# One ring of three PSUM banks for row scores and small results in causal attention, with each key block's products issued behind its score matmuls

## The edit

The two banks `ps_s` and the bank `ps_misc` become one ring of three banks `ps_r`. Row scores and small results take its places in the order in which they are issued, and each waits for the reader of the result three places before. In a block all four score matmuls and all row-score units now come first, alternating; then both kinds of products of the block two before, back to back; then the block's small result. "max" of the second half moves from block 0 to block 1 and "weight" from block 1 to block 2. The first output projections and transposes behind the last step use the ring too.

```diff
-            MISC = {0: ("max", 1), 1: ("weight", 1), 5: ("max", 0), 8: ("weight", 0), 9: ("behind", 1), 10: ("behind", 0)}
+            MISC = {1: ("max", 1), 2: ("weight", 1), 5: ("max", 0), 8: ("weight", 0), 9: ("behind", 1), 10: ("behind", 0)}
...
-            ps_s = [ps(f"ps_s{i}", [P, HALF], F32) for i in range(2)]
+            ps_r = [ps(f"ps_r{i}", [P, HALF], F32) for i in range(R_BANKS)]
...
-            ps_misc = ps("ps_misc", [P, HALF], F32)
...
+            RESULTS = []
+            for n in range(-1, STEPS):
+                for blk in range(NBLK):
+                    if 0 <= n < STEPS - 1:
+                        RESULTS += [("rows", n + 1, u) for u in UNITS_OF[blk]]
+                    if blk in MISC and (n >= 0 if blk < 3 else n < STEPS - 1):
+                        RESULTS.append((n,) + MISC[blk])
+            PLACE = {key: k for k, key in enumerate(RESULTS)}
...
+                def await_bank(k):
+                    if k < R_BANKS:
+                        return
+                    old = RESULTS[k - R_BANKS]
+                    if old[0] == "rows":
+                        pe.wait_ge(unit_read, NU * old[1] + old[2] + 1)
+                    else:
+                        pe.wait_ge(misc_read, misc_no(old[0], old[1:]) + 1)
...
                         def next_unit():
                             if units:
                                 u = units.pop(0)
-                                wait(pe, unit_read, NU * (n + 1) + u - 1)
-                                row_scores(pe, ps_s[u % 2], n + 1, u)
+                                await_bank(PLACE["rows", n + 1, u])
+                                row_scores(pe, result_bank(("rows", n + 1, u)), n + 1, u)
 
                         if n >= 0:
-                            transposed_scores(n, blk, 0)
-                            next_unit()
-                            transposed_scores(n, blk, 1)
-                            products(NBLK * n + blk - LAG, sums=False)
-                            next_unit()
-                            transposed_scores(n, blk, 2)
-                            products(NBLK * n + blk - LAG, sums=True)
-                            next_unit()
-                            transposed_scores(n, blk, 3)
-                        if blk in MISC and (n >= 0 if blk < 2 else n < STEPS - 1):
-                            misc(n, MISC[blk])
+                            for h in range(GH):
+                                transposed_scores(n, blk, h)
+                                if h < GH - 1:
+                                    next_unit()
                         while units:
                             next_unit()
+                        if n >= 0:
+                            products(NBLK * n + blk - LAG, sums=False)
+                            products(NBLK * n + blk - LAG, sums=True)
+                        if blk in MISC and (n >= 0 if blk < 3 else n < STEPS - 1):
+                            misc(n, MISC[blk])
```

More of the change, by code:

```diff
@@ L893, in adaln_block @@
             SQ = 32
+            R_BANKS = 3
             def first_query(blk):
@@ L971, in misc_no, with result_bank, first_bank @@
                 return NMISC * n + (NMISC - 2) + MISC_AT[key]
+            RESULTS = []
[6 more added lines that the diff above has]
+            PLACE = {key: k for k, key in enumerate(RESULTS)}
+            def result_bank(key):
+                return ps_r[PLACE[key] % R_BANKS]
+            def first_bank(k):
+                return ps_r[(len(RESULTS) + k) % R_BANKS]
             def rest_no(n, half):
@@ L1152, in misc @@
                     what, half = key
-                    wait(pe, misc_read, misc_no(n, key))
+                    await_bank(PLACE[(n,) + key])
+                    bank = result_bank((n,) + key)
                     if what == "max":
@@ L1156, in misc @@
                         for t in range(SHORT):
-                            ins = pe.transpose(ps_misc[0:NPART * GH, t * P:(t + 1) * P], nbias[:, t].rearrange("p z h -> p (z h)").bitcast(F32), ident[:])
+                            ins = pe.transpose(bank[0:NPART * GH, t * P:(t + 1) * P], nbias[:, t].rearrange("p z h -> p (z h)").bitcast(F32), ident[:])
                     elif what == "weight":
-                        ins = pe.matmul(ps_misc[:], pick_r[:], cT[:], start=True, stop=True)
+                        pe.wait_ge(misc_read, misc_no(n, ("max", half)) + 1)
+                        ins = pe.matmul(bank[:], pick_r[:], cT[:], start=True, stop=True)
                     else:
@@ L1163, in misc @@
                         for t in range(SHORT):
-                            ins = pe.matmul(ps_misc[:, t * P:(t + 1) * P], v_sb[(n + 1) % 2][:, half * SHORT + t, :], behind[:], start=True, stop=True)
+                            ins = pe.matmul(bank[:, t * P:(t + 1) * P], v_sb[(n + 1) % 2][:, half * SHORT + t, :], behind[:], start=True, stop=True)
                     ins.then_inc(misc_done, 1)
@@ L1168, in first_project @@
                     pe.wait_ge(first_attn_in, (a + 1) * 2 * DMA)
-                    if a < 2:
-                        pe.wait_ge(unit_read, NU * STEPS)
+                    if a < R_BANKS:
+                        await_bank(len(RESULTS) + a)
                     else:
-                        pe.wait_ge(first_freed, a - 1)
+                        pe.wait_ge(first_freed, a - R_BANKS + 1)
                     terms = [(g, x, y) for g in range(NG) for x, y in ((0, 0), (0, 1), (1, 0))]
                     for z, (g, x, y) in enumerate(terms):
-                        ins = pe.matmul(ps_s[a % 2][:], first_attn[x][:, g, :], woT[y][:, g, :], start=(z == 0), stop=(z == len(terms) - 1))
+                        ins = pe.matmul(first_bank(a)[:], first_attn[x][:, g, :], woT[y][:, g, :], start=(z == 0), stop=(z == len(terms) - 1))
                     ins.then_inc(first_filled, 1)
@@ L1179, in first_turn @@
                     pe.wait_ge(xhat_done, 4)
-                    pe.wait_ge(first_freed, 4 + p - 1)
+                    pe.wait_ge(first_freed, 4 + p - R_BANKS + 1)
                     for a in range(4):
-                        ins = pe.transpose(ps_s[p % 2][:, a * P:(a + 1) * P], xhat[:, a, TURNS[p] * P:(TURNS[p] + 1) * P], ident[:])
+                        ins = pe.transpose(first_bank(4 + p)[:, a * P:(a + 1) * P], xhat[:, a, TURNS[p] * P:(TURNS[p] + 1) * P], ident[:])
                     ins.then_inc(first_filled, 1)
@@ L1227, in misc @@
                     act.wait_ge(misc_done, misc_no(n, key) + 1)
+                    bank = result_bank((n,) + key)
                     if what == "max":
                         wait(act, max_loaded[1 - half], (n + 1) * NPART * DMA)
-                        act.activation(cT[:], ps_misc[0:NPART * GH, :], ACT.Copy).then_inc(misc_read, 1)
+                        act.activation(cT[:], bank[0:NPART * GH, :], ACT.Copy).then_inc(misc_read, 1)
                         act.wait_ge(misc_read, misc_no(n, key) + 1)
@@ L1240, in misc @@
                             act.wait_ge(ones_done, 2 * GH)
-                        ins = act.activation(e0[:], ps_misc[:], ACT.Exp)
+                        ins = act.activation(e0[:], bank[:], ACT.Exp)
                     else:
@@ L1251, in misc @@
                                 act.wait_ge(table_done, 3)
-                            ins = act.activation(vbehind[:, tile * P:(tile + 1) * P], ps_misc[:, t * P:(t + 1) * P], ACT.Identity,
+                            ins = act.activation(vbehind[:, tile * P:(tile + 1) * P], bank[:, t * P:(t + 1) * P], ACT.Identity,
                                                  bias=vbehind[:, (tile + 1) * P:(tile + 1) * P + 1])
@@ L1279, in _ @@
                     act.wait_ge(h_full, p + 1)
-                    act.activation(h_part[0][:, TURNS[p], :], ps_s[p % 2][:], ACT.Copy).then_inc(h_hi, 1)
+                    act.activation(h_part[0][:, TURNS[p], :], first_bank(4 + p)[:], ACT.Copy).then_inc(h_hi, 1)
                 high_attention(STEPS - 1, 1)
@@ L1315, in first_residual @@
                     wait(dve, x1_done, a)
-                    dve.tensor_tensor(first_yg[:], ps_s[a % 2][:], first_gate[:], ALU.mult).then_inc(first_freed, 1)
+                    dve.tensor_tensor(first_yg[:], first_bank(a)[:], first_gate[:], ALU.mult).then_inc(first_freed, 1)
                     dve.wait_ge(first_freed, a + 1)
@@ L1327, in first_hidden_full @@
                     dve.wait_ge(first_filled, 4 + p + 1)
-                    dve.tensor_scalar(ps_s[p % 2][:], ps_s[p % 2][:], modT[:, CB, k, 0:1], modT[:, SB, k, 0:1], ALU.mult, ALU.add).then_inc(h_full, 1)
+                    dve.tensor_scalar(first_bank(4 + p)[:], first_bank(4 + p)[:], modT[:, CB, k, 0:1], modT[:, SB, k, 0:1], ALU.mult, ALU.add).then_inc(h_full, 1)
                 def first_hidden_low(p):
@@ L1332, in first_hidden_low @@
                     dve.wait_ge(h_hi, p + 1)
```

(4 more changed lines are left out.)

## The program it belongs to

```python
def attn(x, Wq, Wk, Wv, Wo):              # x: 4 x 1024 x 512, 16 heads of 32
    q, k, v = (x @ W for W in (Wq, Wk, Wv))          # split by heads
    scores = einsum('bthd,bshd->bhts', q, k)
    scores = scores * tril(ones)          # masked scores are 0, not -inf
    p = softmax(scores / sqrt(1024))
    return einsum('bhts,bshd->bthd', p, v) @ Wo

h = layernorm(x) * (1 + ca) + sa
x = x + ga * attn(h)
h = layernorm(x) * (1 + cb) + sb
x = x + gb * ffn(h)                       # weights unpacked from 4 bits
```

## Where the time went without the edit

| what | value |
|---|---|
| time, median of 3 runs | 1959.35 us (1957.12 to 1966.18) |
| profiled execution: its own time / its span | 1962.62 us / 1960.9 us |
| TensorE (PE) busy in 460 to 1100 us | 95 to 96%, granted clock 1.00 |
| VectorE (DVE) and ScalarE (ACT) busy there | 71 to 72% and 55 to 56% |
| one attention step, "max" of block 0 to that of the next step (684.27 to 732.84 us) | 48.57 us |
| products of one block, one of the two kinds, start to the next matmul's start: 512, 384, 256, 128 columns | 1.00, 0.78, 0.57, 0.36 us |
| PE idle before the first product, until VectorE had read `ps_o` (480 to 1280 us) | 10.0 us in 13 waits |
| PE idle before row scores, until VectorE had read a bank (same stretch) | 9.3 us in 26 waits |

### Profiler output for the unedited kernel

The page is one execution under the profiler, slowest core; times in us unless marked ns, Lnnn a source line. Parts: engine busy times, 40 slices in busy tenths (PEclk is TensorE's granted clock), DMA queues, the critical chain, the costliest instruction groups (busy, mean ns, idle before and its releaser), DMA issues. The chain is left out here.

```text
span 1960.9 us, 30500 instructions
## 1 busy us (share of the span) xinstructions
PE 1809.4 (92%) x9562; PEld 1178.1 (60%) x9562; DVE 1238.5 (63%) x2664; ACT 898.8 (46%) x1742; POOL 795.5 (41%) x724
## 2 busy tenths in 40 slices
PE   7999999699999999999999986989798979898986
PEld 6787787544444444444444444868586858686775
DVE  6645678457777777777777634565556565656664
ACT  2222322255555555555555533444444444444553
POOL 3100000223333333333333323666566656665765
PEclk9999999799999999999999987999899989999998
DMA  7556646724444444444444224111111111112000
GB/s 273 186 194 220 220 169 205 189 71 116 114 115 114 114 115 114 106 108 107 108 107 107 76 62 124 44 60 33 51 44 60 33 59 36 60 33 64 7 22 22
DMA packets 156335, 199.13 MB, mean 102 GB/s; under 512 B 14195, under 2 KB 80755, under 8 KB 155647
## 3 DMA queue, kind: packets, MB, share of 16 engines
q1 hardware_dynamic: 155646, 196.48, 35.3%
q10 hardware_dynamic: 512, 0.53, 0.1%
HBM read 117.78 MB, written 78.66 MB: 100 GB/s over the span
## 5 line engine op out<-in xcount | busy, mean ns | idle before, releaser
L1271 ACT ACTIVATE probsT<-ps_st 128x512 f32<-128x512 f32 (+3 forms) x768 | 347.8, 493 | 344.9 <-PE ps_st L1125 299.9
L1665 PE MATMUL bank<-h_part,guT 128*128 128x512 f32 x1408 | 399.5, 407 | 46.1 <-ACT acc L1743 14.3
L1858 DVE SCALAR_TENSOR_TENSOR acc<-bank,gsc,acc 128x512 f32<-128x512 f32 x352 | 263.8, 749 | 221.6 <-ACT acc L1743 144.4
L1665 PEld LDWEIGHTS bank<-h_part,guT 128*128 128x128 f32 x1408 | 270.1, 195 | 122.6 <-DVE acc L1858 22.2
L187 DVE CUSTOM_DVE_ANT_0 ps_s<-ps_s,lower 128x128 f32<-128x128 f32 (+1 forms) x480 | 230.6, 509 | 157.4 <-PE ps_s L174 154.3
L1674 PE MATMUL ps_y<-dnT,act_part 128*128 128x512 f32 x1056 | 309.6, 407 | 18.0 <-POOL act_part L1593 8.3
L174 PE MATMUL ps_s<-kstack,qstack 96*128 96x512 f32 (+1 forms) x720 | 280.8, 419 | 13.5 <-DVE mx L190 6.3
L1600 POOL TENSOR_TENSOR acc<-acc,second 128x512 f32<-128x512 f32 x176 | 231.6, 1322 | 151.6 <-DVE acc L1858 148.9
L174 PEld LDWEIGHTS ps_s<-kstack,qstack 96*128 96x128 f32 x720 | 129.8, 190 | 259.4 <-DVE mx L187 115.7
L1125 PE MATMUL ps_st<-qstack,kstack 98*128 98x512 f32 (+2 forms) x768 | 267.6, 365 | 6.0 <-ACT probsT L1271 4.7
L1674 PEld LDWEIGHTS ps_y<-dnT,act_part 128*128 128x128 f32 x1056 | 204.5, 196 | 72.2 <-POOL act_part L1593 11.7
(11 more groups left out here) (155 smaller groups left out, 2013.2 us busy)
## 6 DMA issues: line engine op xcount, KB each, us to landing
qstack<-q_hi SPq DMA_DIRECT2D x64, 256.0 KB, 4.5
kstack<-k_hi SPq DMA_DIRECT2D x64, 256.0 KB, 5.8
xh<-in_L_attn_x_dram SPq DMA_DIRECT2D x32, 256.0 KB, 4.2
q_hi<-qk_out SPq DMA_DIRECT2D x32, 256.0 KB, 2.3
q_lo<-qk_out SPq DMA_DIRECT2D x32, 256.0 KB, 2.7
k_hi<-qk_out SPq DMA_DIRECT2D x32, 256.0 KB, 2.0
k_lo<-qk_out SPq DMA_DIRECT2D x32, 256.0 KB, 2.4
v_rows<-v_out SPq DMA_DIRECT2D x32, 256.0 KB, 2.0
```

What stands on the lines that cost most here:

```text
L1271: act.activation(probsT[blk % RING][:, h, at:HALF], ps_st[u % RING][:, at:HALF], ACT.Exp).then_inc(exp_done, 1)
L1665: ins = pe.matmul(span.bank(unit)[:], guT[:, g, o:o + P], h_part[y][:, g, :], start=(y == 0), stop=(y == 1))
L1858: dve.scalar_tensor_tensor(out=a, in0=span.bank(unit)[:], scalar=gsc[:, o:o + 1], in1=a, op0=ALU.mult, op1=ALU.add).then_inc(dve_freed, 1)
```

## On the chip

Change in run time: -2.4%.

The changed kernel takes 1914.41 us (median of 4 runs, 1912.76 to 1917.82) beside 1962.76 us for the kernel before in the same comparison: a ratio of 0.9756, 95% interval 0.9722 to 0.9791, or 48 us less. The profiled execution took 1912.76 us, its span is 1911.0 us, 49.9 us shorter than the span before.

A forecast was written before the change was run, and what follows sets the result against it. TensorE, busy 95 to 96%, bounds attention: 36.7 us dense, 4.1 switches, 6.1 new waits, 0.7 others make 47.6 us a step, 1.0 less; 15 us over 15 steps plus some 4 us give 1941 us, between 1912 and 1972.

The forecast's parts named there:

- its sum: Attention step on TensorE: dense work, switches, new waits and other waits make 47.6 us, 1.0 less than now.
- The saved switch: Attention, TensorE: going between scores and products costs about 0.34 us; a block has two now, one afterwards; 4.1 us a step.
- The waits behind small results: Attention, a block's fourth score: waits of 1.6, 1.6, 1.25 and 1.15 us, 0.25 behind each "weight"; 6.1 us a step.
- the wait for the read-out: Attention, TensorE: together with waits for a bank 19 us in all, which should mostly go.
- The 4 us forecast for the last step: Last attention step, which has no row scores: saves some 4 us.
- dense work: Attention, TensorE: a step's matmuls at the measured distances between starts take 36.7 us.
- other waits: Attention step: waits besides the new ones, perhaps 0.7 us.
- The way to a slower kernel that the forecast named: Attention blocks 2 and 6: VectorE's 3.1 us holds the ring; 2 us more a step, 1971 us; slower had 0.25.

## Review

### Why the prediction was right in direction and wrong in size

The forecast was 1941 us, 18 us less than before; the kernel took 1914.41 us, 48 us less and nearly on the bottom edge of the range.

**The main cause of the measured outcome is two gains that the forecast left out or priced too low, and only then the one that it argued.** One ring over the three banks, which gives row scores a third one, gave some 20 us: with the loop's code at the same place, the kernel before takes 1942.55 us and the kernel with the ring alone, in the old order, 1922.75 us. The place of the feed-forward loop's code gave some 15 us: 60 waits that are already fulfilled (30 instructions), put into the kernel before and nothing else, took it from 1957.05 to 1942.55 us. The new order on top of the ring gave another 8 us, 1922.75 to 1914.41 us. These make 43 of the 48 us: the kernel before took 1957.05 us beside those two runs and 1962.76 us beside the changed kernel, and the 5.7 us between are scatter of the same kernel.

**The step of the forecast that failed first: its sum ended with attention.** It added 15 us for 15 steps and 4 us for the last one, and took the rest of the kernel as unchanged. The feed-forward stage, whose source is the same, fell from 768.58 to 753.15 us. Before, TensorE waited 2.01 and 2.16 us right behind the turn of its loop for nothing that the profile lists, while two instruction loads were under way, and a step with a turn took 5.9 us longer than the same step after the change; the stage had 30 instruction loads on one queue, then 12. With 226 idle instructions more ahead of the loop, 256 together with the change's 30, the changed kernel had the two waits again (2.32 and 2.04 us), the 30 loads and 769.59 us for the stage. With 64 instructions more than the change it had neither, so not every shift matters; which places are bad stays open.

The Trainium skill ("Runtime: NRT & Kernel Launch", section "Instruction fetch mechanics") says that a taken branch whose target is not in the current window forces a load of the target before execution goes on, and that TensorE's instruction memory is 128 KiB, refilled in 16 KiB blocks of 256 instructions. The waits behind the turn, the packets of about 16 KB and the return of the waits after 256 instructions agree. The changed kernel turns its loop without any load (none from 1346 to 1747 us), so a turn is not always paid.

**The saved switch was read rightly and is worth little net.** The forecast took 0.34 us for a switch between scores and products, 4.1 us a step. Afterwards both products of 512 columns take 1.86 us together where two separate ones took 2.00 us, and scores run at 0.23 to 0.24 us throughout. But the new order on top of the ring shortened a step only from 47.09 to 46.65 us. The waits behind small results, 4.8 us a step, hand the gain back, as the forecast said they would: 0.44 + 4.82 = 5.3 us were won before them, near the 4.1 us of switches and the 0.8 us of the wait for the read-out (9.2 us in 12 waits with the ring alone, none afterwards). The 4 us forecast for the last step are not shown: the stretch with it took 87.93 us instead of 92.25, but with 30 idle instructions and attention as before it took 87.86 us.

**Within attention the step that failed is the term of those waits: 6.1 us a step forecast, 4.8 us measured.** The forecast held that the small result just issued would delay the exponential that the fourth score of the next block waits for. In one step, by distances between starts, they are 1.37 and 1.47 us behind the two "max" and 0.99 us behind each "behind"; behind "weight" there is none, where 0.25 us each was assumed. The kind was half wrong too: after a "behind" result it is not the fourth score that waits for an exponential, but the third row-score unit that waits for its ring place. All the rest of a step came out at 46.65 - 4.82 = 41.8 us, beside 41.5 us in the forecast (dense work 36.7, switches 4.1, other waits 0.7). So a step took 46.65 us instead of 47.6 us, and over the 14 steps that can be measured from end to end 27.4 us were saved where 14 us were forecast. These 13.4 us and the 15.4 us of the feed-forward stage make up nearly all of the 31 us by which the trace after (49.9 us shorter) beats the forecast (some 19).

**The worth of the third bank was hidden in how waits are listed.** The trace before lists 9.3 us of idle time of TensorE before row scores, in the 13 steps from 480 us on 0.7 us each; the ring alone saved 1.52 us a step. The forecast's own sum had a sign of it: for the kernel before it gives 36.7 us of dense work, 8.2 for 24 switches and 1.5 for the listed waits, 46.4 us, and the step took 48.57. The timeline before shows where such time hides:

```profile
680.32 0.40 PE L174 MATMUL ps_s<-kstack,qstack 96*128 96x512 f32 x1
680.55 0.39 PE L1125 MATMUL ps_st<-qstack,kstack 98*128 98x512 f32 x1
681.21 0.50 PE L174 MATMUL ps_s<-kstack,qstack 96*128 96x256 f32 x2 [0.27 <-DVE mx L187]
681.55 0.40 PE L1125 MATMUL ps_st<-qstack,kstack 98*128 98x512 f32 x1
```

The row score starts 0.66 us behind the score, 0.43 us more than the 0.23 us without a wait, and the next one follows in 0.34 instead of 0.23 us: 0.54 us lost, 0.27 listed, because idle time counts only from the modelled end of the matmul before. Four such places make up the 1.5 us of a step; two of them are too short to be listed at all.

**The way to a slower kernel that the forecast named did not come.** It was that VectorE's read-out and inversion would hold the shared ring. With the ring in place TensorE is listed with no wait for VectorE before row scores at all. With the new order and the old banks VectorE did hold TensorE up: 29.5 + 27.6 us of listed waits for it in 590 us, 55.09 us a step and 2039.01 us in all, a part of it by a granted clock of 0.93. The order needs the ring; the ring does not need the order.

One more run shows how much of the waits behind small results can be won: with each small result issued ahead of the products, the listed waits fell from 52.2 to 31.8 us in 590 us, but a step only from 46.65 to 46.36 us. There is a new wait for VectorE, up to 1.5 us before "weight", and the clock took most of the rest: six of the 14 steps took 45.4 to 45.5 us, and the eight in which the granted clock fell to its lower level for some 3.4 us behind that wait took 47.0 to 47.1 us.

### What to carry to other kernels

When one buffer is in use six times a step and two others are waited for, one ring over all three can be worth more than a better order, and an order that bunches producers should be judged together with the buffers that it needs. Read what a wait costs from the distances between starts, not from the idle time listed, and put a forecast's sum on the kernel before as well: what it leaves unexplained there is time that a change can win or lose unseen. Where a kernel has a loop in its program, compare the untouched stages as well before a gain is credited to the change: a few instructions more or less ahead of the loop can move the time by as much as the change does, and a version with that many idle instructions tells the two apart.

### What the runs showed of the hardware that was not expected

- The place of a loop in TensorE's program cost 14 to 16 us in a stage of 753 to 770 us: in the kernel before, 30 idle instructions ahead of it took the waits away; in the changed kernel, 226 brought them back and 64 did not. With the waits the stage had 30 instruction loads, without them 12.
- With the new order and the old banks the granted clock was 0.93 over 460 to 1050 us where it was 1.00 before. In one such stretch, 719.8 to 726.6 us, it was 0.50, the lower of the two clock levels, and products of 512 columns took 1.94 us instead of 1.07 us. In the 3 us before it TensorE had waited 0.38 and 0.62 us; a wait of 1.44 us lay inside it.
- The clock also moved 4 us with no change of the work: at the end of attention, behind the same wait of 1.09 us, products of 512 columns took 1.94 us in the profiled execution before and 1.07 us in the one with 30 idle instructions added.
- With small results ahead of the products, eight of 14 steps had one stretch of some 3.4 us at the lower level (0.51 from 529.9 to 533.4 us, behind a wait of 1.50 us) and took 1.5 us longer than the other six, which had waits of the same length and kept 1.00.
